# Expert stage: scatter before the first product, and GELU's output multiplied on GpSimd

### What does this kernel compute?

```python
sim = jnp.einsum('bthpd,hkpd->pbthk', q, keys)
s1, i1 = jax.lax.top_k(sim[0], K)
s2, i2 = jax.lax.top_k(sim[1], K)
all_scores = (s1[..., :, None] + s2[..., None, :]).reshape(B, T, HEADS, K * K)
final_scores, pk = jax.lax.top_k(all_scores, K)
final_idx = jnp.take_along_axis(all_idx, pk, axis=-1)
wd, wu = expert_down[final_idx], expert_up[final_idx]
hidden = jnp.einsum('btd,bthkd->bthk', x_norm, wd)
hidden = jax.nn.gelu(hidden, approximate=False)
hidden = hidden * jax.nn.relu(final_scores)
out = jnp.einsum('bthk,bthkd->btd', hidden, wu)
```

### Which lines change?

Codes of the next chunk are now turned during the second product of this one, in its second half after matmul 16 of 32. A chunk begins with its four scatters; ScalarE copies all scattered weights from PSUM into `g`, in its layout. Then comes the first product; GELU writes pairs of groups into two buffers, and GpSimd multiplies each pair into `g`, with the candidate sums of the next chunk put in after pairs 5 and 11. The second product waits for `g` pair by pair. VectorE no longer multiplies, and adds the second product of a chunk to `x` one chunk later. One fold of its searches (the last but one) adds neighbouring rows instead of distant ones.

```diff
         qt = S.sb("qt", [P, 4, CT])
-        m_copy = [qt[:, 2 * p:2 * p + 2, :].rearrange("p m t -> p (m t)") for p in range(2)]
+        act_out = [qt[:, 2 * p:2 * p + 2, :] for p in range(2)]
         sc = [S.sb(f"sc{p}", [TT, G16, NK]) for p in range(NTILE)]
...
         oh_ready, h_done, gelu_done, m_done, g_done = S.sem("oh_ready"), S.sem("h_done"), S.sem("gelu_done"), S.sem("m_done"), S.sem("g_done")
-        g_done_late, m_copied = S.sem("g_done_late"), S.sem("m_copied")
+        m_copied = S.sem("m_copied")
         halves_done, cand_ready = S.sem("halves_done"), S.sem("cand_ready")
...
         NPAIR = J // 2
-        EARLY = 10
+        TURN_AT = J // 2
         JS = 8
...
-            def next_tables(n, tiles):
-                for t in range(len(tiles)):
-                    candidates(n, t)
-                index_steps(n)
-            next_tables(0, tile_rows(CT))
+            def weigh(n, jp, cols):
+                pool.wait_ge(gelu_done, NPAIR * n + jp + 1)
+                pair = g[:, 2 * jp:2 * jp + 2, 0:cols]
+                nc.gpsimd.tensor_tensor(pair, pair, act_out[jp % 2][:, :, 0:cols], ALU.mult).then_inc(g_done, 1)
+            for t in range(NTILE):
+                candidates(0, t)
+            index_steps(0)
             def chunk(n, p, now, then):
-                for hb in range(LATE, now // HT):
-                    for q in range(4):
-                        pool.wait_ge(m_copied, 4 * (NHB - LATE) * n + 4 * (hb - LATE) + q + 1)
-                        ts = slice(hb * HT + q * GT, hb * HT + (q + 1) * GT)
-                        nc.gpsimd.tensor_tensor(g[:, :, ts], g[:, :, ts], m_copy[q % 2].rearrange("p (t j) -> p j t", j=J),
-                                                ALU.mult).then_inc(g_done_late, 1)
+                tables = dict(zip((5, 11), range(len(tile_rows(then)))))
+                pool.wait_ge(m_copied, 4 * NHB * n + 4 * (now // HT))
+                for jp in range(NPAIR):
+                    weigh(n, jp, now)
+                    if jp in tables:
+                        candidates(n + 1, tables[jp])
                 if then > 0:
-                    next_tables(n + 1, tile_rows(then))
+                    index_steps(n + 1)
             chunks(pool, chunk)
...
-            def hidden(n, p, pairs, cols):
-                for jp in pairs:
+            def hidden(n, p, cols):
+                for jp in range(NPAIR):
                     b = jp % 4
                     if jp < 4:
-                        wait(pe, m_copied, 4 * (NHB - LATE) * n - 3 + jp)
+                        pe.wait_ge(m_copied, 4 * NHB * n + 4 * (cols // HT) - 3 + jp)
                     else:
...
                     if hb == 0:
-                        pe.wait_ge(gelu_done, NPAIR * (n + 1))
-                    elif hb < LATE + 1:
-                        pe.wait_ge(g_done, 4 * LATE * n + 4 * (hb - 1) + q + 1)
+                        wait(pe, gelu_done, NPAIR * n - 3 + q)
                     else:
-                        pe.wait_ge(m_copied, 4 * (NHB - LATE) * n + 4 * (hb - 1 - LATE) + q + 1)
+                        pe.wait_ge(m_copied, 4 * NHB * n + 4 * (hb - 1) + q + 1)
                     for i in range(GT):
...
-            def experts_out(n, cols):
-                n_hb = cols // HT
-                pe.wait_ge(g_done, 4 * LATE * n + 4 * min(LATE, n_hb))
-                pe.wait_ge(g_done_late, 4 * (NHB - LATE) * n + 4 * max(0, n_hb - LATE))
+            def experts_out(n, cols, next_rows):
                 wait(pe, x_done, n)
...
                     for j in range(J):
+                        if m == 0 and j % 2 == 0:
+                            pe.wait_ge(g_done, NPAIR * n + j // 2 + 1)
                         mm = nc.tensor.matmul(out_ps[:, m * CT:m * CT + cols], up[:, j, m * P:(m + 1) * P], g[:, j, 0:cols],
                                               start=(j == 0), stop=(j == J - 1))
+                        if m == KC - 1 and j == TURN_AT:
+                            for t, rows in enumerate(next_rows):
+                                turn(n + 1, t, rows)
                 mm.then_inc(out_done, 1)
...
+            for t in range(NTILE):
+                turn(0, t, TT)
             def chunk(n, p, now, then):
-                hidden(n, p, range(EARLY), now)
-                for t, rows in enumerate(tile_rows(now)):
-                    turn(n, t, rows)
-                hidden(n, p, range(EARLY, NPAIR), now)
                 next_rows = tile_rows(then)
...
                         scores(n + 1, hb - 1, next_rows[hb - 1])
-                experts_out(n, now)
+                hidden(n, p, now)
+                experts_out(n, now, next_rows)
             chunks(pe, chunk)
...
-            def hidden_out(n, pairs, cols):
-                for jp in pairs:
+            def scattered(n, hb):
+                for q in range(4):
+                    act.wait_ge(m_done, 4 * NHB * n + 4 * hb + q + 1)
+                    ts = slice(hb * HT + q * GT, hb * HT + (q + 1) * GT)
+                    nc.scalar.activation(g[:, :, ts], x_ps[q][:, 0:GT * J].rearrange("p (t j) -> p j t", j=J), ACT.Copy).then_inc(m_copied, 1)
+            def hidden_out(n, cols):
+                for jp in range(NPAIR):
                     act.wait_ge(h_done, NPAIR * n + jp + 1)
-                    nc.scalar.activation(g[:, 2 * jp:2 * jp + 2, 0:cols], x_ps[jp % 4][:, 0:2 * CT].rearrange("p (j t) -> p j t", j=2)[:, :, 0:cols],
+                    wait(act, g_done, NPAIR * n + jp - 1)
+                    nc.scalar.activation(act_out[jp % 2][:, :, 0:cols], x_ps[jp % 4][:, 0:2 * CT].rearrange("p (j t) -> p j t", j=2)[:, :, 0:cols],
                                          ACT.Gelu).then_inc(gelu_done, 1)
+            def turned(n, t, rows):
+                act.wait_ge(tr_done, NTILE * n + t + 1)
+                ts = slice(t * TT, t * TT + rows)
+                if t == 0:
+                    wait(act, oh_ready, NHB * n)
+                for dst, c in ((wh_t, 2), (a_t, 0), (b_t, 1)):
+                    ins = nc.scalar.activation(dst[:, ts, :], tr_ps[:, c * TT:c * TT + rows].unsqueeze(2).broadcast_to([P, rows, R]), ACT.Copy)
+                ins.then_inc(tr_ready, 1)
+            for t in range(NTILE):
+                turned(0, t, TT)
             def chunk(n, p, now, then):
+                next_rows = tile_rows(then)
                 wait(act, out_done, n)
-                hidden_out(n, range(EARLY), now)
-                for t, rows in enumerate(tile_rows(now)):
-                    act.wait_ge(tr_done, NTILE * n + t + 1)
-                    ts = slice(t * TT, t * TT + rows)
-                    if t == 0:
-                        wait(act, oh_ready, NHB * n)
-                    for dst, c in ((wh_t, 2), (a_t, 0), (b_t, 1)):
-                        ins = nc.scalar.activation(dst[:, ts, :], tr_ps[:, c * TT:c * TT + rows].unsqueeze(2).broadcast_to([P, rows, R]), ACT.Copy)
-                    ins.then_inc(tr_ready, 1)
-                hidden_out(n, range(EARLY, NPAIR), now)
-                if then > 0:
-                    query_out(n + 1, then)
-                for t, rows in enumerate(tile_rows(then)):
-                    score_out(n + 1, t, rows)
-                for k in range(4 * max(0, now // HT - LATE)):
-                    act.wait_ge(m_done, 4 * NHB * n + 4 * LATE + k + 1)
-                    wait(act, g_done_late, 4 * (NHB - LATE) * n + k - 1)
-                    nc.scalar.activation(m_copy[k % 2], x_ps[k % 4][:, 0:GT * J], ACT.Copy).then_inc(m_copied, 1)
+                for hb in range(now // HT):
+                    scattered(n, hb)
+                    if hb == 0 and then > 0:
+                        wait(act, g_done, NPAIR * n)
+                        query_out(n + 1, then)
+                    if 0 < hb <= len(next_rows):
+                        score_out(n + 1, hb - 1, next_rows[hb - 1])
+                hidden_out(n, now)
+                for t, rows in enumerate(next_rows):
+                    turned(n + 1, t, rows)
             chunks(act, chunk)
...
                     chain.step(nc.vector.tensor_tensor(low, low, high, ALU.add))
+                elif n == H // 4:
+                    pairs = m[:, 0:2 * n, :].rearrange("t (a b) k -> t b a k", b=2)
+                    chain.step(nc.vector.tensor_tensor(m[:, 0:n, :], pairs[:, 0, :, :], pairs[:, 1, :, :], ALU.add))
                 elif n > 1:
...
-                def weigh_last(quarter):
-                    if 0 < hb <= LATE:
-                        weigh(n, hb - 1, quarter)
                 q = hb % 2
...
                 nc.vector.tensor_tensor(view(oh_a[q]), spread(a_t, P), number(P), ALU.is_equal)
-                weigh_last(0)
                 chain.step(nc.vector.tensor_tensor(view(oh_l[q]), spread(b_t, J), number(J), ALU.is_equal))
-                weigh_last(1)
                 chain.wait()
                 nc.vector.tensor_tensor(view(oh_h[q]), view(oh_l[q]), spread(wh_t, J), ALU.mult)
-                weigh_last(2)
```

(25 more changed lines are left out.)

### What does the profiler show before the change?

The page is one execution under the profiler, slowest core; times in us unless marked ns, Lnnn a source line. Parts: engine busy times, 40 slices in busy tenths (PEclk is TensorE's granted clock), DMA queues, the critical chain, the costliest instruction groups (busy, mean ns, idle before and its releaser), DMA issues. The chain is left out here.

```text
span 2389.1 us, 47903 instructions
## 1 busy us (share of the span) xinstructions
PE 1889.5 (79%) x17539; PEld 1539.2 (64%) x17539; DVE 1684.3 (70%) x6987; ACT 669.6 (28%) x1493; POOL 462.3 (19%) x667
## 2 busy tenths in 40 slices
PE   6595899996479788797787977978769699747995
PEld 3364688874468677686676866767658577544653
DVE  3433666645899999999999999999996477430112
ACT  1342355544222131121311213112120255421220
POOL 2002344330020201202112021120220311021111
PEclk8796899998789899898998988989888799858997
DMA  2232444413400000000000000000000233212434
GB/s 60 70 97 59 113 104 106 99 34 113 102 6 5 2 6 1 6 6 1 6 2 6 5 2 6 1 6 2 1 2 1 60 86 83 68 68 82 141 103 122
DMA packets 90420, 110.24 MB, mean 46 GB/s; under 512 B 27168, under 2 KB 79088, under 8 KB 89552
## 3 DMA queue, kind: packets, MB, share of 16 engines
q1 hardware_dynamic: 84672, 99.09, 15.8%
q0 software_dynamic: 3344, 6.53, 0.8%
q10 hardware_dynamic: 2176, 1.61, 0.2%
HBM read 69.84 MB, written 33.83 MB: 43 GB/s over the span
## 5 line engine op out<-in xcount | busy, mean ns | idle before, releaser
L1665 PE MATMUL peer_out_ps<-peer_g,peer_up 128*128 128x256 f32 (+1 forms) x1664 | 379.0, 393 | 85.1 <-issue 77.1
L1665 PEld LDWEIGHTS peer_out_ps<-peer_g,peer_up 128*128 128x128 f32 x1664 | 326.7, 203 | 133.8 <-issue 85.2
L1630 PE MATMUL peer_x_ps<-peer_xc,peer_dt 128*128 128x256 f32 (+1 forms) x1664 | 352.7, 373 | 19.6 <-DMA peer_up<-in_L_ffn_expert_up_dram 19.5
L1630 PEld LDWEIGHTS peer_x_ps<-peer_xc,peer_dt 128*128 128x128 f32 x1664 | 306.8, 191 | 60.3 <-issue 20.6
L1579 POOL TENSOR_TENSOR peer_g<-peer_g,peer_qt 128x512 f32<-128x512 f32 x96 | 153.0, 1636 | 796.0 <-ACT peer_qt L1790 796.0
L1768 ACT ACTIVATE peer_g<-peer_x_ps 128x512 f32<-128x512 f32 (+1 forms) x208 | 119.1, 573 | 637.1 <-PE peer_x_ps L1630 637.0
L1284 DVE TENSOR_REDUCE l_attn_mx<-l_attn_s_ps 98x4 f32<-98x392 f32 (+1 forms) x320 | 175.0, 560 | 142.7 <-PE l_attn_s_ps L1054 101.6
L1654 PE MATMUL peer_x_ps<-peer_oh_h,peer_oh_a 128*128 128x32 bf16 x3136 | 171.5, 181 | 111.2 <-DVE peer_oh_l L1995 95.6
L1654 PEld LDWEIGHTS peer_x_ps<-peer_oh_h,peer_oh_a 128*128 128x128 bf16 x3136 | 165.1, 99 | 128.5 <-DVE peer_oh_l L1995 63.5
L1988 DVE TENSOR_TENSOR peer_oh_a<-peer_a_t,peer_iota_f 128x8192 bf16<-128x8192 bf16 x49 | 216.6, 4421 | 1.3
L1205 ACT ACTIVATE l_attn_pt<-l_attn_st_ps 98x392 f32<-98x392 f32 x320 | 148.2, 492 | 147.1 <-PE l_attn_st_ps L1067 146.0
(11 more groups left out here) (325 smaller groups left out, 3460.4 us busy)
## 6 DMA issues: line engine op xcount, KB each, us to landing
moe_w<-in_L_ffn_w_dram SPq DMA_DIRECT2D x16, 1024.0 KB, 7.8
l_attn_pieces_q_dram<-l_attn_pieces_q SPq DMA_DIRECT2D x16, 294.0 KB, 3.9
l_attn_pieces_k_dram<-l_attn_pieces_k SPq DMA_DIRECT2D x16, 294.0 KB, 3.2
l_attn_stq<-l_attn_pieces_q_dram SPq DMA_DIRECT2D x16, 294.0 KB
l_attn_stk<-l_attn_pieces_k_dram SPq DMA_DIRECT2D x16, 294.0 KB
peer_g<-n_L_ffn_expert_down_dram SPq DMA_DIRECT2D x8, 512.0 KB
peer_up<-in_L_ffn_expert_up_dram SPq DMA_DIRECT2D x2, 2048.0 KB, 17.6
moe_expert_in<-l_blank SPq DMA_DIRECT2D x16, 197.5 KB
```

The lines of the kernel that those rows point to most:

```text
L1630: mm = nc.tensor.matmul(x_ps[b][:, jj * CT:jj * CT + cols], dt[:, k, 2 * jp + jj, :], xc[p][:, k, 0:cols], start=(k == 0), stop=(k == KC - 1))
L1665: mm = nc.tensor.matmul(out_ps[:, m * CT:m * CT + cols], up[:, j, m * P:(m + 1) * P], g[:, j, 0:cols], start=(j == 0), stop=(j == J - 1))
```

### What were the times without the change?

| what | before |
|---|---|
| median time of three runs | 2386.52 us |
| span of the profiled execution | 2389.1 us |
| first and last start of the second product | 704.2 and 1860.8 us |
| period of a chunk: ScalarE's copy of the turned codes starts at 653.47 and, five chunks on, at 1148.64 us | 99.0 us |
| ScalarE's GELU of one pair, start to start, in the first product | 1.73 us |
| busy over the whole span: PE, DVE, ACT, POOL | 79%, 70%, 28%, 19% |

### What happened to the run time?

Run time went down by 1.4%.

The changed kernel takes 2350.24 us (median of four runs, 2347.7 to 2359.43), the kernel before 2387.02 us: a ratio of 0.986, 95% interval 0.984 to 0.988, some 37 us less. The forecast was 2312 us, 75 us less, with a range of 2285 to 2352; the measured time lies just inside its upper end. The profiled execution has a span of 2346.0 us.

The account below looks back on a forecast made before the run. The prediction took VectorE to bound the expert stage, with TensorE nearly equal: cycles of 91.5 and 91.7 us interlock at 92.7, saving 6.3 us a chunk, 76 in twelve, while start and end cancel. Forecast 2312 us, range 2285 to 2352.

Parts of the forecast that it names:

- What bounds the stage: Expert stage, twelve full chunks of 99.0 us: VectorE bounds it, busy some 94.4 us of a period.
- 94.4 - 5.4 = 89.0 us and about 2.5 for turning codes: 91.5 us: VectorE's cycle per chunk: eight multiplications of 0.68 us leave it, and about 2.5 us of waiting for turned codes is added.
- TensorE's stall of 7.2 us before the second product: TensorE's wait in each chunk before the change; claimed to disappear with the new order.
- TensorE's round of 91.7 us: TensorE's cycle per chunk, from the turn through scatters and products: 82.7 - 1.5 + 10.5, about 91.7 us.
- 10.5 us of waits for one-hots: TensorE's waits per chunk for VectorE's one-hots at the four scatters, claimed to grow from 7.3 to about 10.5 us.
- The second product: TensorE's second product, 30.3 us a chunk, claimed to become 1 to 2 us shorter, nearer the first product's 28.0 us.
- The two cycles are nearly equal and interlock, so I take 92.7: VectorE's 91.5 us and TensorE's 91.7 us per chunk combined into 92.7 us: 6.3 us less a chunk, 76 in twelve.
- GpSimd keeps up and the tables are absorbed: First product: GpSimd multiplies a pair in 1.59 us, under TensorE's 1.73; buffers absorb its 3 us of table work.
- The rival: GpSimd's multiplication slows to over 2.3 us, TensorE's clock falls: period over 100 us, about 2400 us; chance of slower 0.05.
- about +10 and -12 us cancel: Stage ends: turn no longer behind ten first-product pairs at the start; last 64 tokens' products behind their scatter at the end.

### Why the prediction had the direction right and the gain twice too large

The main cause of the outcome: a chunk of 256 tokens is as long as VectorE's round of work and waits, and the change took 4.5 us of work a chunk from that round (94.5 to 90.0 us busy) and gave back 1 us of idle time (4.6 to 5.5 us). The steady chunk of 99.0 us became 95.5, and the twelve periods together 44.8 us shorter; the start of the stage gained 4.4 us and its end lost 13.3. Two runs show that VectorE's round decides. 3.7 us more of VectorE's work a chunk made the kernel 43 us slower (2393.3 us), while some 3.4 us more of TensorE's work a chunk changed nothing (2349.5 us). With the old order kept and only VectorE's eight multiplications a chunk left out, the kernel took 2335.1 us: the relief of VectorE is all of the gain, and the new order, which moves those multiplications to GpSimd, lost some 15 us of it.

Of the 38 us by which the forecast missed, 31 lie in the chunks (6.3 us each were forecast, 75.6 in twelve, and 44.8 measured) and 7 in the start and the end.

- **What bounds the stage: right.** The prediction named VectorE, from 95% busy in the steady chunks. The Trainium skill, "Perfetto Trace Analysis", section "Identifying the Most-Contended Engine", says to find the limiting engine by its occupancy and to improve that one first; by this rule the change was aimed well, and the trace agrees. The rule is about busy time; idle time that the change itself adds to that engine was the rest of the matter.
- **The failed step: "94.4 - 5.4 = 89.0 us and about 2.5 for turning codes: 91.5 us".** It is VectorE's round of work and waits, 4.0 us too short; the forecast then took 92.7 us for the chunk, and 95.5 were measured. Busy time was 90.0 us, as eight instructions recorded at 0.68 us overlap their neighbours and free 4.5 us, not 5.4 (1.0 us, with 0.1 of the busy time from which the sum started). The wait for the turned codes is 2.7 us (0.2). The gaps between dependent instructions, 1.3 us in both kernels, were dropped from the sum, though they are in the period of 99.0 us from which it started. And VectorE waits 1.5 us for the end of the second product before it adds it to `x`. That adds up: 91.5 + 1.0 + 0.2 + 1.3 + 1.5 = 95.5.
- **The wait that was overlooked.** The turn stands inside the second product, so TensorE waits there 4.2 us for the codes and 2.6 us between the tiles, and only then does the rest of the product. VectorE's addition of that product to `x` waits for that end. With the addition moved behind the next block of one-hots the kernel took 2336.1 us, and with the turn moved 8 matmuls later 2338.9 us: 14 and 11 us less, and 14.2 and 14.3 in the length of the stage. The prediction wrote that TensorE's stall of 7.2 us before the second product disappears, and it did; it didn't ask where TensorE would stand instead.
- **TensorE's round of 91.7 us: about right, by errors that offset each other.** This number is right by luck. Without the wait for codes the round was 95.5 - 4.2 = 91.3 us. Its work in the old chunk was 80.6 us, not 82.7: a window of 96.5 us was scaled up to 99.0, although a window that isn't a whole number of chunks doesn't hold its share of every phase. Of the 10.5 us of waits for one-hots, 6.9 were seen; the wait of 2.6 us between the two tiles, which both kernels have, was not in the sum. The second product didn't get shorter (0.238 us a pass, after 0.237): the granted clock was 0.50 for its first 3 us behind the old stall, and is 0.50 for 3.6 us behind the stall in its middle.
- **"The two cycles are nearly equal and interlock, so I take 92.7": wrong as a bound.** Only VectorE's decides; the TensorE round has 4 us to spare in it. They do touch, at VectorE's two waits on work of TensorE, and these took 2.7 + 1.5 us where the prediction had about 2.5 and another 1.2 for the interlock.
- **GpSimd keeps up and the tables are absorbed: right.** It multiplied in 1.27 us a pair, and the only sign in the first product is one wait of 1.3 us of ScalarE for it in a chunk. The rival, GpSimd slowed beside VectorE to over 2.3 us, did not come: in the full chunks but the last all its multiplications fall beside VectorE's searches, and none took over 1.29 us.
- **Start and end, "about +10 and -12 us cancel": the end right, the start half.** Between the first search and the last addition of the stage, the start gained 4.4 us and the end lost 13.3, so they don't cancel but cost 8.9 us.

What stays open: the length of the end was read from the trace, and no run put the first product of the last 64 tokens back ahead of their scatter.

### What carries over to other kernels?

When one engine fills a loop, write the period as that engine's work plus every wait and gap of its own, check that the sum gives the measured period before the change, and only then change terms. A stall that was moved on a second engine cost nothing by itself here, but look for the first instruction of the full engine that depends on what lies behind the stall; here that dependence cost 1.5 us a chunk, and moving one addition, or the turn, got it back. Take windows of whole periods, and take the busy time that a removed instruction frees from a difference of windows, not from its own duration. Compare the length of the changed stage between two landmarks inside it: stages that nobody touched moved the two spans by 7 us here.

### What was unexpected of the hardware?

- A stall of TensorE is paid twice. After 4.2 us of idleness the granted clock was 0.50 (1.2 GHz), three transposes took 0.90 us where they took 0.49 before the change, with no idle time ahead of them, and 30 passes 9.2 us, 0.31 each for 0.22 where the clock was 1.00. With more TensorE work ahead of the turn, so that the idle time was 1.9 us or less, the transposes of the first tile took 0.49 to 0.56 us, and ten chunks 94.5 us in the mean instead of 95.3. The clock often fell all the same, behind the next wait of 2.6 us: in about half of the chunks the transposes of the second tile took 0.87 or 0.88 us, and in the others 0.52 to 0.63. More work made the steady chunk no slower, and seemingly a little faster.
- GpSimd multiplies 512 fp32 elements a partition in a median of 1.27 us where both inputs are read in storage order, and took 1.51 us before, where one input was read with a step of 32 floats. The Trainium skill, "GPSIMD Engine Reference", section "Performance pitfalls for Q7 kernels", gives, for kernels written for GpSimd's own cores, about half more time per element for reads with a step over 8 bytes. The two traces agree in direction, with 19% more; no run changed the step alone.
- In eleven full chunks before the change the first of the eight multiplications ran for 0.55 to 0.80 us beside the last of VectorE's one-hot products and took 1.93 to 2.18 us. In the last full chunk three of these multiplications took 10.48 us beside VectorE's one-hots, the longest 5.6 us, and two of VectorE's products 2.39 and 2.50 us, for 1.22 elsewhere. The Trainium skill, "GPSIMD Engine Reference", section "Key points", says that GpSimd shares its SBUF interfaces with VectorE and that they contend when a VectorE instruction has two SBUF inputs, as the one-hots' comparison and products have. The trace agrees: beside the searches the multiplications took 1.51 us in the median. The changed kernel keeps the two apart but for two multiplications in its last full chunk, beside VectorE's comparison of codes, which took 1.89 and 1.71 us for 1.27.
